# Value product of a head pair ahead of the next pair's transposes on TensorE

## What was changed

Within the pair loop the value product of pair j-1 is issued before the transposes of pair j instead of after them; in the last batch, the waits and the small matmuls of the router that stood between transposes and product of pair 1 stay ahead of the product, and so are now ahead of the transposes too. At a batch's end the first scores of the next batch are issued before the last value product instead of after it. Only TensorE's order changes; no instruction is added or taken away.

```diff
                 a.pe_scores(pe, b, j + 1)
             elif b + 1 < B:
                 a.pe_qk(pe, b + 1)
-            a.pe_transposes(pe, b, j)
             if j == 1 and b == B - 1:
                 rt.read(pe, layer, 0)
                 if routed:
...
                 norm.ready(pe, own)
             if j:
                 a.pe_pv(pe, b, j - 1)
-        a.pe_pv(pe, b, a.NP - 1)
+            a.pe_transposes(pe, b, j)
         if b + 1 < B:
             a.pe_scores(pe, b + 1, 0)
+        a.pe_pv(pe, b, a.NP - 1)
         a.pe_out(pe, b)
```

## What the kernel has to compute

```python
# layer 2 (layer 1: 8 heads, rotary on the context keys, no mask)
q = ln_lat @ Wq                                    # (4, 256, 16*64)
kv = jnp.concatenate([xn, ln_lat], axis=1) @ Wkv   # 64 + 256 keys
k, v = jnp.split(kv, 2, axis=-1)
q, k, v = (to_heads(q), to_heads(k), to_heads(v))
weight = jnp.einsum('bhld,bhnd->bhln', q * scale, k * scale)
weight = jnp.where(full_mask[:, None, None, :], weight, neg)
weight = jax.nn.softmax(weight.astype(jnp.float32), axis=-1)
out = jnp.einsum('bhln,bhnd->bhld', weight, v)
return out.transpose(0, 2, 1, 3).reshape(b, l, heads * dim_head) @ Wout
```

## The kernel as it stood

| | |
|---|---|
| median of 3 runs | 1179.99 us (1176.1 to 1180.37) |
| profiled execution, its own time / span | 1177.98 us / 1176.2 us |
| granted TensorE clock, mean | 0.906 |
| TensorE busy | 962.3 us (82%) |
| VectorE busy | 713.8 us (61%) |
| ScalarE busy | 463.2 us (39%) |
| GpSimd busy | 220.4 us (19%) |
| value products (L1435), 576 matmuls | busy 81.3 us, idle before them 4.9 us |
| transposes (L1421), 384 | busy 70.9 us, idle before them 12.9 us |
| scores (L1405), 384 matmuls | busy 71.3 us, idle before them 14.7 us |

### One profiled run, no edit

One profiled execution on the slowest core, in us unless ns is written; L12 is line 12 of the kernel. 1 busy time (PEld: TensorE's weight loads), 2 busy tenths in 40 slices (PEclk: granted clock), 3 DMA queues, 4 the chain that ended last, 5 costly groups with the idle time before them and its releaser, 6 DMA issues.

```text
span 1176.2 us, 16901 instructions
## 1 busy us (share of the span) xinstructions
PE 962.3 (82%) x5734; PEld 730.8 (62%) x5734; DVE 713.8 (61%) x3080; ACT 463.2 (39%) x1131; POOL 220.4 (19%) x223
## 2 busy tenths in 40 slices
PE   3244534799999988888999698979899899987998
PEld 1132423599966556874646365567789688865797
DVE  3999999532166664237675866678751767246434
ACT  2223223244346545546575455624042134231321
POOL 3242425023200001211000400050331310110211
PEclk9556656799999998999999899989999899986999
DMA  7000000022200004853000000000111000000693
GB/s 275 3 2 0 1 1 1 1 72 91 99 1 1 1 1 142 259 169 148 2 1 1 1 1 1 1 1 1 53 55 54 18 19 1 18 27 1 226 333 122
DMA packets 30197, 64.87 MB, mean 55 GB/s; under 512 B 2712, under 2 KB 18848, under 8 KB 29216
## 3 DMA queue, kind: packets, MB, share of 16 engines
q1 hardware_dynamic: 28064, 59.56, 14.8%
q0 software_dynamic: 1024, 2.10, 0.5%
q10 hardware_dynamic: 1024, 2.14, 0.5%
HBM read 58.02 MB, written 5.77 MB: 54 GB/s over the span
## 4 chain that ended last, share of the span: by engine, by line
PE 55%; DVE 14%; ACT 7%; issue 2%; DMA 2%; POOL 2%; SPq 0%; ACTq 0%; DVEq 0%
PE ps L780 15%; ACT a_probs L1478 5%; PE ps L840 5%; PE ps L1898 4%; PE ps L1435 4%; PE ps L1254 3%; DVE a_probs L1545 3%; PE ps L1095 3%; PE ps L1390 2%; PE ps L1405 2%; PE ps L1353 2%; PE ps L1451 2%; PE ps L1421 2%; PE ps L1370 2%; DVE a_negmax L1528 1%
## 5 line engine op out<-in xcount | busy, mean ns | idle before, releaser
L1478 ACT ACTIVATE a_probs<-ps,a_negmax 128x320 f32<-128x320 f32 x192 | 98.5, 525 | 94.4 <-DVE a_negmax L1528 94.4
L1528 DVE TENSOR_REDUCE a_negmax<-ps 128x1 f32<-128x320 f32 x192 | 80.7, 482 | 20.4 <-PE ps L1405 19.3
L1435 PE MATMUL ps<-a_probsT,a_v 128*64 128x256 f32 (+1 forms) x576 | 81.3, 400 | 4.9 <-ACT a_oT L1494 4.6
L1405 PE MATMUL ps<-a_k,a_q 64*128 64x320 f32 x384 | 71.3, 477 | 14.7 <-ACT a_probs L1478 14.3
L1421 PE MATMUL ps<-consts_sb,a_probs 128*128 128x128 f32 x384 | 70.9, 286 | 12.9 <-DVE a_probs L1545 7.4
L1910 ACT ACTIVATE f_h<-ps,vecs_sb 128x512 f32<-128x512 f32 x64 | 44.1, 689 | 90.9 <-PE ps L780 90.6
L569 DVE MATCH_REPLACE8 a_w<-a_top,a_w 128x64 f32<-128x64 f32 x384 | 74.9, 208 | 0.0
L490 PE MATMUL ps<-consts_sb,a_prob 128*128 128x128 f32 x64 | 14.8, 409 | 69.0 <-POOL a_prob L616 42.4
L1421 PEld LDWEIGHTS ps<-consts_sb,a_probs 128*128 128x128 f32 x384 | 47.6, 146 | 35.6 <-ACT a_probsT L1486 22.0
L1545 DVE TENSOR_SCALAR a_probs<-a_probs,a_sums 128x320 f32<-128x320 f32 x192 | 68.7, 421 | 1.7
L2015 DVE SCALAR_TENSOR_TENSOR x_res<-ps,r_comb,x_res 128x128 f32<-128x128 f32 x64 | 18.0, 344 | 74.3 <-PE ps L1898 74.3
(11 more groups left out here) (283 smaller groups left out, 2385.4 us busy)
## 6 DMA issues: line engine op xcount, KB each, us to landing
wf_sb<-wf_dram SPq DMA_DIRECT2D x24, 512.0 KB, 3.5
ws_sb<-wf_dram SPq DMA_DIRECT2D x16, 768.0 KB, 6.1
ws_sb<-wf_dram SPq DMA_DIRECT2D x22, 514.0 KB, 5.4
ws_sb<-ws_dram SPq DMA_DIRECT2D x4, 1024.0 KB, 5.8
wa_sb<-wf_dram SPq DMA_DIRECT2D x5, 768.0 KB, 6.0
routed_y<-wf_sb SPq DMA_DIRECT2D x8, 256.0 KB, 5.8
ws_sb<-ws_dram SPq DMA_DIRECT2D x4, 512.0 KB, 6.0
routed_x<-f_w_high SPq DMA_DIRECT2D x2, 704.0 KB, 11.7
```

The lines of the kernel that those rows point to most:

```text
L1405: k.nc.tensor.matmul(k.ps[:, m, 0:self.KEYS], k.aq[64 * hh:64 * hh + 64, j, qt * P:(qt + 1) * P], k.ak[64 * hh:64 * hh + 64, j, :], start= ...
L1435: mm = k.nc.tensor.matmul(k.ps[64 * hh:64 * hh + 64, 7, 0:S], k.av[0:r, c, h * 64:(h + 1) * 64], k.apt[0:r, j % 2, hh, c, :], start=(c == ...
L1478: k.nc.scalar.activation(k.ap[:, slot, :], k.ps[:, m, 0:self.KEYS], ACT.Exp, bias=k.anm[:, slot:slot + 1], scale=1.0, accum_out=k.asm[:, s ...
L1528: v.tensor_reduce(k.anm[:, slot:slot + 1], k.ps[:, m, 0:self.KEYS], AX, ALU.max, negate=True).then_inc(self.s_mx, 1)
```

## A guess before measuring

Layer 2's pairs were bound by a three-engine cycle of 4.63 us, layer 1's by TensorE at 4.33. Layer 2 7, layer 1 4 to 5, batch ends 1, router 1, minus 1 to 2: 12 us slower, 1191.5 us, range 1183 to 1202.

## Timing with the edit

Change in run time: +1.5%.

The change made the kernel slower: 1195.66 us (1192.1 to 1198.79, 4 runs) against 1178.41 us (1176.1 to 1180.37), a ratio of 1.0146 with an interval of 1.011 to 1.0183. Measured again later, as the last experiment, it took 1189.48 us (1184.84 to 1196.22, 11 runs) against 1175.23 us, a ratio of 1.01 (1.0067 to 1.0133). So the medians put the cost at 14 to 17 us; the interval of each is some 4 us to either side.

The account below looks back on a forecast made before the run.

Parts of the forecast that it names:

- the loops: Pair loops of layers 1 and 2: longer turns cost 7 us in layer 2 and 4 to 5 in layer 1.
- The length of the loop: Pair loop through VectorE and the exponentials: about 9.8 us for two pairs, 4.9 each, against 4.63 in layer 2 before.
- The number of turns: Pairs that get longer: 24 to 28 in layer 2 at 0.27 us, 8 to 12 in layer 1 at 0.45.
- Batch ends: Next scores fill the last product's wait, but the output projection awaits the last context copy: about even, 1 us more.
- The router's reads: Last batch: the router's reads now stand ahead of a pair's transposes, costing 1 us.
- VectorE's bursts of normalization: Normalization work on VectorE hides some of the delay: minus 1 to 2 us.
- The way it could have ended faster: Batch ends save 0.6 us six times, next scores start 2 us earlier, loops lose nothing: 1174 us; faster 0.07.

## Looking back

### Why the prediction was right, and where it was not

The forecast was 1191.5 us, 12 us slower, within 1183 to 1202. Measured were 1195.66 and, in a second measurement on its own base, 1189.48 us: 17 and 14 us slower. Direction, range and mechanism held; two terms of the sum were too large, and one was missing. That the total of 12 us came so near is in part luck: the loops were put at 11 to 12 us and cost about 6.4, and low clock, which was put at nothing, made up for it.

**The main cause.** In the new order a pair's value product must wait for ScalarE's copy of the transposed probabilities and for its context copy of the pair before, which empties the one PSUM bank that products are written to; the next transposes stand behind the product. This closes a loop of copy, context copy, product, transposes. Before, the transposes stood ahead of the product, and by the time it came the context copy was done. With all context copies but the last of each batch left out, the new order took 1178.32 us and the old 1174.38: 3.9 us apart instead of 14 to 17. A pair in the middle of a batch of layer 2 then takes 4.67 us instead of 4.94 and 4.79.

How much of the loss hangs on that copy is known only roughly. By the medians it is 10 to 13 us, but the ten runs of the new order without the copies had a higher granted clock than those of the old (0.9085 against 0.9039 on average), so part of this difference may be clock. By the profiles, layers 1 and 2 up to their last output projections are 5.3 us apart without the copies and 11.8 and 15.4 with them, so 7 to 10 us. What is left sits at the batch ends, 0.6 to 0.7 us each. Leaving the copies out takes away the wait and the 0.41 us of ScalarE together, so it does not part the two; but in the old order it changed nothing per pair (4.63 us with and without), so ScalarE's time alone does not limit there. Whatever low clock came with the waits went with them.

**The length of the loop** was forecast as 9.8 us for two pairs in layer 2; the profile shows 4.94 and 4.79, 9.73 together, against 4.63 each before. For layer 1 4.78 were in the forecast (0.45 over 4.33), 4.67 is what the timeline shows. Both lengths are right to a few per cent; what was added per pair is 0.24 us against 0.27 forecast in layer 2, and 0.34 against 0.45 in layer 1.

**The number of turns was mis-sized.** The sum took 24 to 28 pairs in layer 2 and 8 to 12 in layer 1. The first product of a batch finds hardly anything to wait for (0.16 to 0.21 us), and at the batch's end TensorE is paced by the projections. Only the steps between the transposes of pairs 1 to 6 get longer: 5 per batch in layer 2, and only one per batch in layer 1. So layer 2 loses 20 times 0.25, 5 us where 7 were forecast, and layer 1 4 times 0.34, 1.4 us where 4 to 5 were.

**Batch ends** were forecast as about even, 1 us in all. From the first key projection to the output projection a batch end takes 0.3 us more, 2 us for six. The early scores do what they should: with the loop's new order but the old batch end, the same stretch takes 0.7 us more still. But the wait of the last product is larger than the one that there was (1.54 us without the scores, against 0.57 before), and the output projection now waits 0.48 for the last context copy. In the last batch, which has no next scores, both last products wait 1.54 us bare.

**The router's reads** ahead of a pair's transposes were put at 1 us. TensorE's idle time before the products that is ended by the router's steps on VectorE rose from 0.3 to 2.3 us; how much of it reached the end was not parted.

**VectorE's bursts of normalization** were to hide 1 to 2 us. By the second profile the third batch of layer 2, which has such work among its pairs, became 1.6 us longer, as did the second, which has none (from output projection to output projection 66.7 to 68.3 and 56.1 to 57.7 us). Nothing of this term shows.

**The low clock was missing from the sum.** At the end of layer 1 the output projection runs from 457 us into a stretch at 0.72 granted, and takes 3.3 to 3.5 us up to the next stage instead of 1.9 (in both profiles of the change); before, it was done at 457.1. Around 564 us a stretch at 0.57 to 0.60 granted in both profiles costs 2.6 us, against two kernels that kept full clock there: one with idle matmuls in the waits, and one without them, in which only the batch ends were as before. And in the first profile alone, a stretch at 1.2 GHz from about 768 us made the last output projection 6.67 instead of 3.84 us long, 4.6 us with the products and transposes ahead of it, and one at 0.79 over 528 to 536 us made the first value projections 1.7 us longer. These sum to 4.2 us in the second profile, some 10 in the first. They are read from profiles; that they come from the change's waits is not shown: filling those waits with idle matmuls left the time where it was (1188.92 against 1189.48 us), with low stretches elsewhere, and cost 1.6 us of its own in layer 2. Nor do all runs show it: in the second measurement the mean granted clock was 0.903 with the change (11 runs) and 0.904 before (20 runs); as an estimate from these means, that is under 4 us more at the lower level, worth at most 2 us. In the first it was 0.896 (four runs), against 0.906 in the profile before, which fits its larger loss. What is left for the longer loops, the batch ends and the router's reads is, by the second profile, 2.1 us in layer 1 (3.7 less 1.6) and 7.1 in layer 2 (9.7 less 2.6), 9.2 together where 12 were forecast; with the 4.2 us at the low clock and 0.9 us outside the two layers it makes the 14.3 us between the spans.

**The way it could have ended faster** was that the next batch's scores come 2 us earlier and shorten the way to its first transposes. They do come 2.2 us earlier, counted from the first projection (11.2 instead of 13.4 us at layer 2's batch ends), but nothing follows: output projection and value projections stand between them and those transposes on TensorE, and it is these that take the time.

### What to carry to other kernels

When work of an older item is moved ahead of work of a newer one on a full engine, look at what the moved work waits for. A product that was free to run late because its only output bank had been emptied meanwhile will close a loop through the engine that empties it, once it stands first. Count the turns in which the new wait is really met: the first and last items of a short loop often don't meet it, and a loop of four has only one. And idle time that appears between matmuls is not always worth filling: idle matmuls cost whatever they take beyond the wait. Four of them, 0.9 us, ahead of waits of 0.4 to 0.5 made a pair 0.3 us longer, and the kernel took 1206.64 us; two of them where nothing waited cost 0.4 us.

### What was not expected of the hardware

Two profiles of the same program show the granted clock falling at partly the same places (0.79 over 440 to 448 us, as in the kernel before, and 0.57 to 0.60 over 560 to 568 us) and partly at others (0.50 over 768 to 776 us in one, 1.00 in the other), with layer 2 6.5 us apart. The Trainium skill (TensorE: Matmul & The Clock Gate, Part 1: The HAM clock gate) says that the number of slow matmuls at a kernel's start varies from run to run of the same kernel. It speaks of the start alone; these profiles show such a variation in the middle of a kernel. The 11 runs of the change in the second measurement spread over 11.4 us, the 20 of the kernel before beside them over 16.8 us; so differences of a few microseconds in one profile of such a kernel are not yet those of its median. Four matmuls with a 128x64 weight and 128 columns in f32 show as eight records 0.11 us apart, some 0.9 us in all, and their records interleave with those of the product issued behind them. The 12 records of a value product are likewise 6 matmuls of the program.
